# Moving the first strip's weighted values ahead of the next block's query product on TensorE

**Profiler page.** The page is one execution under the profiler, slowest core; times in us unless marked ns, Lnnn a source line. Parts: engine busy times, 40 slices in busy tenths (PEclk is TensorE's granted clock), DMA queues, the critical chain, the costliest instruction groups (busy, mean ns, idle before and its releaser), DMA issues.

```text
span 103.4 us, 1955 instructions; the slowest of 8 cores (102.4 to 103.4 us)
## 1 busy us (share of the span) xinstructions
PE 84.8 (82%) x641; PEld 61.5 (59%) x641; DVE 60.5 (59%) x210; ACT 62.4 (60%) x220; POOL 33.6 (33%) x89
## 2 busy tenths in 40 slices
PE   5998988898888988898999967977988789798810
PEld 3566766666676767575298344634735669496700
DVE  1174666667657766666658088269549707437572
ACT  2607664876657754663398289859869965363510
POOL 6563622563134513652500004102302302732600
PEclk9999999999999999999999999999999999999998
DMA  1488998810000000000000000000000000000001
GB/s 9 151 214 151 273 279 244 316 57 3 0 0 0 0 0 0 0 6 0 0 0 0 6 0 0 3 0 3 6 0 0 0 0 0 0 6 0 0 0 51
DMA packets 1894, 4.60 MB, mean 44 GB/s; under 512 B 214, under 2 KB 860, under 8 KB 1884
## 3 DMA queue, kind: packets, MB, share of 16 engines
q1 hardware_dynamic: 1728, 4.21, 15.4%
q10 hardware_dynamic: 156, 0.27, 0.7%
HBM read 4.34 MB, written 0.13 MB: 43 GB/s over the span
## 4 chain that ended last, share of the span: by engine, by line
PE 57%; DVE 21%; ACT 8%; issue 5%; POOL 3%; DMA 3%; DVEq 0%; POOLq 0%
PE psum L807 17%; PE psum L804 8%; ACT ek L633 5%; PE psum L855 5%; PE psum L1004 4%; DVE hT L418 4%; PE psum L812 4%; DVE nkmax L423 4%; PE psum L985 3%; DMA own<-in_own 3%; PE psum L991 3%; PE psum L1013 3%; POOL rstd L349 3%; PE psum L1048 3%; DVE stats L505 2%
## 5 line engine op out<-in xcount | busy, mean ns | idle before, releaser
L728 ACT ACTIVATE prob<-psum,negmax 128x128 f32<-128x128 f32 x64 | 17.3, 397 | 3.1 <-DVE negmax L520 2.9
L349 POOL TENSOR_TENSOR rstd<-mv,minus_half 128x1 f32<-128x1 f32 x9 | 5.0, 552 | 32.8 <-DVE mv L507 32.8
L520 DVE TENSOR_REDUCE negmax<-psum 128x4 f32<-128x512 f32 x16 | 10.4, 678 | 8.1 <-PE psum L985 7.0
L812 PE MATMUL psum<-fill 128*128 128x256 bf16 x67 | 11.3, 320 | 1.4 <-DVE fill L386 1.2
L275 POOL TENSOR_TENSOR rstd<-var,minus_half 128x1 f32<-128x1 f32 x12 | 6.6, 551 | 17.6 <-DVE var L403 17.6
L633 ACT ACTIVATE ek<-psum,nkmax 128x128 f32<-128x128 f32 x12 | 4.4, 367 | 11.8 <-DVE nkmax L423 11.8
L812 PEld LDWEIGHTS psum<-fill 128*128 128x128 bf16 x67 | 7.6, 115 | 4.3 <-DVE fill L386 1.2
L991 PE MATMUL psum<-ident,prob 128*128 128x128 f32 x64 | 9.6, 275 | 0.5 <-ACT prob L728 0.3
L418 DVE TENSOR_SCALAR hT<-psum,own 128x128 f32<-128x128 f32 x12 | 4.9, 410 | 5.7 <-PE psum L804 5.7
L807 PE MATMUL psum<-w_layer,hT 128*128 128x128 f32 x24 | 5.8, 322 | 2.8 <-DVE hT L418 2.8
L991 PEld LDWEIGHTS psum<-ident,prob 128*128 128x128 f32 x64 | 7.3, 142 | 1.2 <-ACT prob L728 1.2
(11 more groups left out here) (136 smaller groups left out, 198.6 us busy)
## 6 DMA issues: line engine op xcount, KB each, us to landing
w<-in_w SPq DMA_DIRECT2D x2, 512.0 KB, 14.3
row<-in_rows SPq DMA_DIRECT2D x1, 896.0 KB, 12.8
w_layer<-in_w_layer SPq DMA_DIRECT2D x1, 768.0 KB, 8.6
w_layer<-in_w_layer SPq DMA_DIRECT2D x2, 256.0 KB, 3.6
w_att<-in_w_att SPq DMA_DIRECT2D x1, 512.0 KB, 10.6
w_layer<-in_w_layer ACTq DMA_DIRECT2D x1, 256.0 KB, 3.5
context<-in_context SPq DMA_DIRECT2D x1, 128.0 KB, 3.9
out<-result SPq DMA_DIRECT2D x2, 64.0 KB, 1.6
```

The source lines that it names most:

```text
L349: pool.tensor_tensor(m.rstd2[b][:, :], m.mv[b][:, 1:2], m.minus_half[:, :], ALU.pow).then_inc(s.rstd2_done[b], 1)
L520: dve.tensor_reduce(m.negmax[b][:, HS * r:HS * r + HS], m.banks[b][:, r, :].rearrange("p (j n) -> p j n", j=HS), AX.X, ALU.max, negate=Tru ...
L728: last = act.activation(m.prob[b][:, h, :], m.banks[b][:, r, P * j:P * j + P], ACT.Exp, bias=m.negmax[b][:, h:h + 1])
L812: pe.matmul(m.banks[b][:, bank, 2 * P:], m.fill[:, 0:P], m.fill[:, 0:2 * P], start=True, stop=True)
```

**Old kernel.**

- time, median of 3 runs: 105.15 us (105.1 to 105.25)
- profiled execution: its time: 105.15 us
- its span, slowest core (core 7): 103.4 us (all cores: 102.4 to 103.4)
- mean granted TensorE clock, per core: 0.988 to 1.000
- PE busy: 84.8 us (82%)
- PEld busy: 61.5 us (59%)
- DVE busy: 60.5 us (59%)
- ACT busy: 62.4 us (60%)
- POOL busy: 33.6 us (33%)
- chain that ended last: PE, DVE, ACT, issue: 57%, 21%, 8%, 5% of the span

**Computes.**

```python
def _mha(q_in, kv_in, wq, bq, wk, bk, wv, bv, wo, bo, causal):   # S = 128, D = 128, H = 16, DH = 8
    q = (q_in @ wq + bq).reshape(b, s, H, DH).transpose(0, 2, 1, 3)
    k = (kv_in @ wk + bk).reshape(b, s, H, DH).transpose(0, 2, 1, 3)
    v = (kv_in @ wv + bv).reshape(b, s, H, DH).transpose(0, 2, 1, 3)
    scores = einsum('bhqd,bhkd->bhqk', q, k) / sqrt(DH)
    if causal:
        scores = where(mask, scores, -inf)
    attn = softmax(scores, axis=-1)
    out = einsum('bhqk,bhkd->bhqd', attn, v)
    out = out.transpose(0, 2, 1, 3).reshape(b, s, d)
    return out @ wo + bo
...
x = _mha(decoder_input, decoder_input, ..., True)
x = _layer_norm(x + decoder_input, sa_g, sa_bt)
y = _mha(x, encoder_output, ..., False)
y = _layer_norm(y + x, ca_g, ca_bt)
h = relu(y @ f_w1 + f_b1) @ f_w2 + f_b2
return _layer_norm(h + y, f_g, f_bt)
```

**Patch.** In every attention block TensorE makes the weighted values of strip 0 after the transposes of strip 2, ahead of the products for the other batch, and no longer after the transposes of strip 3. The instructions, their waits and their operands are the same; four products of each block stand in another place. The other engines' programs are not touched.

```diff
@@ def attention(b, t), in tensor_program @@
         probs(b, t, 1)
         next_features(other, before)
         probs(b, t, 2)
+        weighted(b, t, 0)
         next_projections(other, before)
         probs(b, t, 3)
-        weighted(b, t, 0)
         weighted(b, t, 1)
         weighted(b, t, 2)
         if before < CROSS:
```

**Predicted.** TensorE was taken to bound the stretches that the change touches. The blocks' -0.04, -0.04, +0.11 and -0.10 us sum to -0.07 us, nearly nothing, for a forecast of 105.05 us, range 104.5 to 105.45 us.

**Effect.** About level: a run takes 0.19% less time than it did.

The kernel takes 104.89 us with the change (median of 19 runs) against 105.1 us (19 runs of the kernel before beside them). The ratio is 0.9981, with a 95% interval of 0.9972 to 0.9990: faster by 0.19%, or 0.20 us. One slow run of the changed kernel, of 106.39 us, is left out of the ratio. The forecast was 105.05 us.

A forecast was written before the change was run, and what follows sets the result against it.

The forecast's parts named there:

- the price of the change of width: Around the moved strip: load port idle 0.17 us ahead and 0.20 us behind, paid once more in each block.
- The sum: Per block, strip cost less gap less give-back: +0.11 us first, -0.04 us each middle, -0.10 us last; -0.07 us in all.
- What it gives back: In the old place, one strip out of TensorE's chain: 0.20 us in each of four blocks.
- its own share of the cost: In the new place, the strip itself: 0.17 to 0.20 us of 0.54 to 0.57 us in all.
- the two other outcomes: Idle stretches not charged again, overlapping the features' wait: 104.4 us; later query product delaying copies: 105.6 us.
- The first block loses: First block: gap 0.24 us, query product put back about 0.31 us, 0.20 us given back, so +0.11 us.
- The prediction's way to a slower kernel: Later query product delays first block's key and value copies, last block's relus; 0.15 us lost in three blocks, 105.6 us; slower 0.20.

**Why the prediction was right.**

**The main cause.** The change takes the weighted values of one strip (four heads, products with 32-column weights), 0.22 us, out of TensorE's chain in each block and puts them where TensorE waits for the next block's features. There they cost 0.53 us: 0.17 us idle for the load port (the loading of weights, PEld in the profile) ahead, 0.16 us of loads, 0.20 us idle behind. The wait that it fills is only 0.24 us long in the first block, 0.39 us in the middle ones and 0.45 us in the last, so the query product comes later by 0.53 us less the wait: 0.29, 0.14, 0.14 and 0.08 us. Less the 0.22 us given back, this makes +0.07, -0.08, -0.08 and -0.14 us; the blocks measured +0.06, -0.07, -0.09 and -0.15 us, together -0.25 us, beside 0.20 us (0.19%) in the time.

**The idle time around narrow weights is the price of the change of width.** The prediction read the idle 0.17 us ahead of 32-column weights and 0.20 us behind them as that price, and charged it to the moved strip once more; without it, it would have said 104.4 us and not 105.05 us. This step was right. With the moved strip as one product with full 128-column weights (which leaves out the right weighted values of heads 0 to 3), the idle time around it fell from 0.37 us to 0.09 us, most of that a wait for its own probabilities, and the kernel took 104.34 us against 105.13 us, though the strip's loads were longer (0.30 us against 0.16 us). The same substitute in the old place changed nothing in the time (ratio 0.9997), but the idle time moved: none ahead of the strip any more, and 0.12 us between it and the narrow strips behind it. With the narrow strip placed behind the query product, where there was no wait to be filled, the kernel took 106.37 us. This last kernel also shows what the load port waits for; the timeline of its first block:

```profile
55.45 0.39 PE L807 MATMUL psum<-w_att,xT 128*128 128x128 f32 x2
...
55.76 0.16 PEld L1004 LDWEIGHTS psum<-probT,v 128*32 128x32 f32 x8
55.76 0.42 PE L1004 MATMUL psum<-probT,v 128*32 128x128 f32 x8
56.12 0.42 PEld L991 LDWEIGHTS psum<-ident,prob 128*128 128x128 f32 x4 [0.20 <-issue]
```

The full products end at 55.84 by the profile's model, and the narrow load begins 0.08 us before that; the narrow products end at 56.18, and the full load begins 0.06 us before. Between products of one width a load runs further ahead: with full weights in the new place, the strip's load began at 64.28 while the transposes ahead of it ended at 64.45. So in these traces, at a change of width, the products in flight are nearly through before a weight is loaded; the ends are modelled, so whether the array is quite empty by then isn't shown. The Trainium skill states it as a rule ("TensorEngine Tiling (Array Packing)", Key Properties: "Changing tiling mode (not just tile) drains the TensorE"). These traces agree as far as modelled ends can tell, with 0.17 us and 0.20 us of idle load port beside it.

**The sum was right in its sign in each block, and too high by 0.03 to 0.05 us in each.** The prediction took the strip's cost in its new place less the wait there, and less what the strip gives back in the old one: +0.11, -0.04, -0.04 and -0.10 us. The terms that were off are the strip's own. What it gives back was sized as a third of the 0.59 us of the three strips' loads, 0.20 us, and its own share of the cost as 0.17 to 0.20 us. But the first strip behind a change of width takes 0.16 us and each one that follows 0.21 to 0.22 us: 16 loads took 0.38 us and 24 took 0.59 us. Alone in its new place the strip is a first one and costs 0.16 us; taken from a row of three it gives back a further one, 0.22 us. So the cost was 0.53 us where the sum had about 0.55 us, and the gain 0.22 us where it had 0.20 us: 0.04 us a block, which is most of the difference between the forecast -0.07 us and the measured -0.25 us. The forecast put 0.48 on a time within 0.2% and 0.32 on a faster one. That the measured 0.19% is on the inner side is luck: the interval, 0.10% to 0.28%, reaches over the edge, and the blocks' 0.25 us are 0.24% of the time. The 105.05 us are also not quite the sum, which makes 105.08 us of the 105.15 us known then, and the range of 104.5 to 105.45 us left out the times that the prediction itself gave for the two other outcomes, 104.4 and 105.6 us.

**The first block loses.** Said as +0.11 us and measured as +0.06 us: its wait is only 0.24 us against 0.39 us in the middle blocks, and 0.12 us of the difference is VectorE's copy of the features, which takes 0.28 us there and 0.40 us in a middle block. With the first block left alone it went back to its old length (8.89 us) and the three others kept their gains.

**The later copies didn't cost more.** The prediction's way to a slower kernel was that the copies behind the query product would be held up, by 0.15 us in three blocks. In the first block the copies of query, keys and values begin 0.53, 0.75 and 1.42 us after the query product's load, in both kernels, so they are put back with it and no further. In the last block ScalarE has them (four hidden products, then strip 3's probabilities, then the weighted values), and it did become what ends the wait. The copy of the weighted values before the change, and then ScalarE's timeline after it:

```profile
84.02 0.49 ACT L735 ACTIVATE weightedT<-psum 128x384 f32<-128x384 f32 x1 [0.23 <-PE psum L1004]
```

```profile
81.90 1.14 ACT L753 ACTIVATE hidden<-psum,own 128x128 f32<-128x128 f32 x4 [0.18 <-PE psum L807]
83.00 0.60 ACT L759 ACTIVATE probT<-psum 128x512 f32<-128x512 f32 x1
83.61 0.49 ACT L735 ACTIVATE weightedT<-psum 128x384 f32<-128x384 f32 x1
```

The copy of the weighted values now runs right behind that of the probabilities, where before the change it waited 0.23 us for TensorE. That is the 0.22 us that the move gives back there, used up to 0.01 us. So taking more narrow work out of that stretch of TensorE should give nothing more in the last block; no run here tried it.

**What to carry to other kernels.**

A gap on TensorE isn't free for products of another width: before moving narrow products into a gap, add the idle time that the profile shows ahead of and behind such a group (here 0.37 us, against 0.16 us of loads), and compare the sum with the gap. Idle time at a change of weight width can be such a price, whether the profile marks it "issue" or names another engine whose work had ended well before; keep groups of one width together, or fill a gap with products that have the width of their neighbours. And size one item of a row by the difference between rows of different length, as the first of a row and the later ones don't cost the same.

**What the runs showed of the hardware.**

- A round trip from full to 32-column weights and back took 0.17 and 0.20 us of idle load port around 0.16 us of loads. Where the narrow weights stood behind two loads of one product rather than behind four transposes, the way in took 0.12 us, both with the narrow strip behind the query product and with a full-width strip ahead of the narrow ones.
- A change of width ended a wait that the profile puts down to another engine: the load behind the moved strip is marked as waiting for the features' copy, which had ended 0.19 us earlier (64.66 to 64.85), and where nothing but that copy held it, the load followed in 0.05 us.
- One product with full weights loaded in 0.30 us, and the four narrow ones whose place it took in 0.16 us (0.22 us in a row with others); in the old place the kernel's time was the same for both.
